# A graph layer on one core: the iota of the right one-hot and the ones of the left one-hot read from PSUM

## The chip, the cores and the metric

The kernel runs on one core of one Trainium2 chip. The metric is device microseconds of one execution; the time before is the median of three runs. All durations of single instructions come from one profiled execution.

## The reference

Two layers of a gated graph convolution over 3125 nodes with 128 features and 50000 edges with 64 features. The edges are sorted by their target `dst`.

```python
h = relu(layernorm(x))
for Wf, bf, Ws, bs, gamma, beta, rmean, rvar in two layers:
    z = concat([h[dst], h[src], edge_attr])          # 50000 x 320
    msg = sigmoid(z @ Wf + bf) * softplus(z @ Ws + bs)
    summed = segment_sum(msg, dst)
    cnt = segment_sum(ones, dst)
    out = summed / maximum(cnt, 1)
    h = (out - rmean) * rsqrt(rvar + 1e-5) * gamma + beta + h
return x + h
```

## The kernel before

The product of z with the weights is split. For every node two rows of 256 are computed once per layer and stored in device memory: `a_table` (the part that belongs to a target) and `b_table` (the part that belongs to a source). What remains per edge is one row of each table, plus the product of the edge's own 64 features.

The edges are worked off in 98 quads per layer (196 in all; a number m counts through both layers, n within one). A quad is four tiles of 128 edges, in two groups of two tiles; since edges are sorted, the targets of a group lie within a window of 64 nodes.

- POOL (GpSimd) issues, per tile, one indirect DMA (line 504) that gathers 128 rows of `b_table` by `src_i` into a ring of 12 slots of four tiles. It waits for a slot to be free (`z_ready` of the quad 12 before), which is all that holds it inside a layer. The last quad of a layer has three tiles, so a layer has 391 gathers.
- SP loads the edge features into the lower half of `left` and the window of 64 rows of `a_table` into `right`. ScalarE's queue loads `dst_b`, the targets of a quad's edges, repeated on 64 partitions.
- VectorE makes the *left one-hot* (`lefts`, line 1025, two instructions per quad): it compares `dst_b` with the partition's target number and multiplies with a block of ones that lies in PSUM. It makes the *right one-hot* (`hots`, line 1035, one per quad): it compares `iota_f` (0 to 63, repeated over four tiles) with `rel` (each edge's place in its window, repeated 64 times). Both operands of the latter are in SBUF.
- PE multiplies `left` (one-hot and edge features) with `right` (window and weights) into `ps_z` (line 621). VectorE adds the gathered rows (`add_z`, line 976), which needs the product and the gather. ScalarE works out exponentials and logarithms (lines 783 to 790), VectorE bounds and multiplies (985, 997), and PE sums the messages by the right one-hot into `ps_s` (644; in layer 0 also the counts, 629). VectorE adds the sums to `acc` (1004).

`ps_s` is two PSUM banks of 512 columns, used by quads of even and odd number. A quad's sums and counts take columns 0 to 255. Columns 256 to 511 hold the ones (rows 0 to 63), written anew by VectorE at the start of a layer (`fast`, line 1042); towards the end of layer 0, when all one-hots of the layer are made, the counts of its last two quads go there.

The order on VectorE is written out by hand: in step n it does `add_z(n)`, then, for the quads named in `DUE`, work on 128 nodes that are complete (lines 931 to 958), then `bound` and `multiply` of quad n-1, `add_quad` of n-2 in two halves, with `lefts` of n+2 between them, and `hots` of n+2 last. `hots` and `lefts` of quad m read the bank of quad m-2, whose sums `add_quad` has just taken. Between the layers, the tables of layer 1 are completed and stored before its first gather.

Of the kernel before, what the change touches and what calls it, by code (L numbers as in the profile page):

```python
# [33 lines left out]
P = 128  # L34
# [7 lines left out]
TQ = 4  # L42
QE = TQ * P
QUADS = -(-N_EDGES // QE)
# [4 lines left out]
TG = TQ // GQ  # L49
GROUPS = QUADS * GQ  # L50
W = 64
SL = 12
HS = 6
# [5 lines left out]
TP = 5  # L59
TURN_N = CH // TP  # L60
SQ = 32
ONES = 512 - TG * P
LAST = N_NODES // P
BNS = 6
LN_EPS = 1e-5
# [31 lines left out]
def build(nc, x, src_cols, dst_cols, dst_row, dst_first, edge_t, w_node_in, w_edge_in, bias_in, bn_in, out):  # L97
    ctx = ExitStack()
    with ctx:
        def sb(name, shape, dt=F32):  # L100
            return ctx.enter_context(nc.sbuf_tensor(name, shape, dt))

        def ps(name, shape, dt=F32):
            return ctx.enter_context(nc.psum_tensor(name, shape, dt))

        def sem(name):
            return ctx.enter_context(nc.semaphore(name))
# [43 lines left out]
        iota_f = sb("iota_f", [P, P])  # L151
# [8 lines left out]
        hot = sb("hot", [P, HS, TQ, W])  # L160
# [28 lines left out]
        ps_s = [ps(f"ps_s{i}", [P, 512]) for i in range(2)]  # L189
# [23 lines left out]
        def groups(m):  # L213

            return [range(g * TG, min(g * TG + TG, tiles(m))) for g in range(GQ)]
# [62 lines left out]
        ones_ready = sem("ones_ready")  # L278
# [32 lines left out]
        def added(m, g):  # L311

            return GQ * m + g + 1 + (2 * GQ if m >= QUADS - 3 else 0)
# [241 lines left out]
        def _(pe):  # L555
# [54 lines left out]
            def layer(l, sorted_edges):  # L610
# [14 lines left out]
                def count_sums(m, g, to):  # L625

                    bits = hot[:, m % HS, :, :].bitcast(BF16).rearrange("p t (w two) -> p t w two", two=2)
                    for i, k in enumerate(groups(m)[g]):
                        mm = nc.tensor.matmul(to, ones_bf[:], bits[:, k, :, 1],  # L629
                                              start=i == 0, stop=i == len(groups(m)[g]) - 1)  # L630
                    return mm

                def sums(n):

                    m = n + l * QUADS
                    pe.wait_ge(msg_ready, m + 1)
                    if l == 0 and n == QUADS - 2:
                        pe.wait_ge(acc_done, added(m - 2, GQ - 1) + 2 * GQ)
                    elif m >= 2:
                        pe.wait_ge(acc_done, added(m - 2, GQ - 1))  # L640
                    to = ps_s[m % 2][:, 0:GQ * 2 * W].rearrange("p (g s w) -> p g s w", g=GQ, s=2)
                    for g in range(GQ):
                        for i, k in enumerate(groups(m)[g]):
                            mm = nc.tensor.matmul(to[:, g, 0, :], msg[:, m % 2, k, :], hot[:, m % HS, k, :],  # L644
                                                  start=i == 0, stop=i == len(groups(m)[g]) - 1)
                        if l == 0 and n < QUADS - 2:
                            mm = count_sums(m, g, to[:, g, 1, :])
                    if l == 0 and n == QUADS - 4:
                        pe.wait_ge(hots_ready, QUADS)
                        for g in range(GQ):  # L650
                            count_sums(QUADS - 2, g, ps_s[m % 2][:, ONES + g * W:ONES + (g + 1) * W])
                        for g in range(GQ):
                            mm = count_sums(QUADS - 1, g, ps_s[m % 2][:, ONES + (2 + g) * W:ONES + (3 + g) * W])
                    mm.then_inc(sums_mm, 1)

                def fast():
# [183 lines left out]
        def _(dve):  # L840
            done = [0]
# [119 lines left out]
            def layer(l, sorted_edges):  # L961
# [55 lines left out]
                def lefts(m):  # L1017

                    n = m % QUADS
                    dve.wait_ge(dst_in[m % ES], loads(m))  # L1020
                    if m >= ES:
                        dve.wait_ge(z_mm, m - ES + 1)
                    for g in range(GQ):
                        part = slice(g * TG * P, (g + 1) * TG * P)
                        nc.vector.scalar_tensor_tensor(left[0:W, m % ES, part], dst_b[:, m % ES, part],  # L1025
                                                       target[:, n * GQ + g:n * GQ + g + 1],
                                                       ps_s[m % 2][0:W, ONES:ONES + TG * P],
                                                       ALU.is_equal, ALU.mult)

                def hots(m):  # L1030

                    n = m % QUADS
                    if m >= HS:
                        dve.wait_ge(sums_mm, m - HS + 1)
                    nc.vector.tensor_tensor(  # L1035
                        hot[:, m % HS], iota_f[:, 0:W].unsqueeze(1).to_broadcast((P, TQ, W)),
                        rel[:, n * TQ:(n + 1) * TQ].unsqueeze(2).to_broadcast((P, TQ, W)),
                        ALU.is_equal).then_inc(hots_ready, 1)

                def fast():  # L1040
                    for i in range(2):
                        nc.vector.memset(ps_s[i][0:W, ONES:ONES + TG * P], 1.0).then_inc(ones_ready, 1)
                    dve.wait_ge(ones_ready, 2 * (l + 1))
                    for m in range(l * QUADS, l * QUADS + 2):
                        lefts(m)
                        hots(m)
                    for n in range(QUADS):
                        m = n + l * QUADS
                        add_z(n)
                        if n - 2 in range(QUADS - 4):  # L1050
                            window_rows(n - 2)
                        if n - 80 in range(4):
                            window_rows(QUADS - 4 + n - 80)
                        if l == 1 and n == 2:
                            dve.wait_ge(acc_zero, 2)
                        if l == 0 and n - 3 in DUE:
                            dve.wait_ge(acc_done, added(m - 3, GQ - 1))
                            turn_counts(DUE.index(n - 3), chunks(DUE.index(n - 3)))
                        if l == 0 and n - 4 in DUE:
                            mean_part(0, DUE.index(n - 4))  # L1060
                        if l == 1 and n - 3 in DUE:
                            dve.wait_ge(acc_done, added(m - 3, GQ - 1))
                            mean_part(1, DUE.index(n - 3))
                        if n >= 1:
                            bound(n - 1)
                        if l == 0 and n - 3 in DUE:
                            invert_counts(DUE.index(n - 3), chunks(DUE.index(n - 3)))
                        if l == 0 and n - 4 in DUE:
                            node_part_in(0, DUE.index(n - 4))
                        if l == 1 and n - 3 in DUE:  # L1070
                            node_part_in(1, DUE.index(n - 3))
                        if n >= 1:
                            multiply(n - 1)
                        if n >= 2:
                            add_quad(n - 2, 0)
                        if n + 2 < QUADS:
                            lefts(m + 2)
                        if n >= 2:
                            add_quad(n - 2, 1)
                        if n + 2 < QUADS:  # L1080
                            hots(m + 2)
                        if l == 0 and n == QUADS - 2:
                            done = added(m - 2, GQ - 1)
                            for i in range(2 * GQ):
                                add_sums(QUADS - 2 + i // GQ, i % GQ, 1,
                                         ps_s[m % 2][:, ONES + i * W:ONES + (i + 1) * W], done + i)

                    if l == 0:
                        dve.wait_ge(acc_done, added(QUADS - 3, GQ - 1))
                        turn_counts(SINGLE, rest)  # L1090
                    bound(QUADS - 1)
                    multiply(QUADS - 1)
                    if l == 0:
                        invert_counts(SINGLE, rest)
                    else:
                        dve.wait_ge(acc_done, added(2 * QUADS - 3, GQ - 1))
                    mean_part(l, SINGLE)
                    node_part_in(l, SINGLE)
                    for n in (QUADS - 2, QUADS - 1):
                        for g in range(GQ):  # L1100
                            add_quad(n, g)
                    dve.wait_ge(acc_done, added((l + 1) * QUADS - 1, GQ - 1))
                    mean_part(l, SINGLE + 1)
                    node_part_in(l, SINGLE + 1)
# [110 lines left out]
```

## Time and profile before

| | us |
|---|---|
| median of 3 runs | 1068.37 |
| lowest and highest of these | 1063.7, 1068.45 |
| the profiled execution, its own time | 1065.5 |
| its span, first to last instruction | 1063.7 |

Engines in the profile: PE is the matmul engine (PEld its weight loads), DVE is VectorE, ACT is ScalarE, POOL is GpSimd, SP the sync engine. L1035 is line 1035 of the kernel. A row "A <- B" in the waits says that A's engine sat idle until B was done; "issue" there means that the engine waited for nothing that the profile shows. A DMA that a wait needed but whose landing has no record of its own can also stand behind it. `work` and `gath_high` are the lower and the upper half of the gather's ring. Busy shares are averages over the span: they don't say which engine the others wait for.

### The profile page before, as it was taken

The page shows a single profiled execution, that of the slowest core. Times are in us where ns is not written, and L with a number is a line of the kernel's source. Part 1 is how long each engine was busy: PE and PEld are TensorE (multiplying, and loading weights), DVE is VectorE, ACT ScalarE, POOL GpSimd, SP SyncE. Part 2 cuts the span into 40 slices and gives each one's busy share as a digit, 9 for nine tenths or more (in the row PEclk, how much of TensorE's full clock was granted, in tenths as well). Part 3 has the DMA queues.
Part 4 walks back from the last instruction along what each step waited for, and adds up shares of the span by engine and source line. Part 5 has one row for each costly group of instructions (what it writes and reads, how often), then busy time and mean ns, then how long its engine had stood idle before and what let it go on. Part 6 is the DMA issues. An engine that isn't in the chain of part 4 may idle for free. (4 is left out here: it accounts for less than half of the span.)

```text
span 1063.7 us, 17738 instructions
## 1 busy us (share of the span) xinstructions
PE 804.5 (76%) x3844; PEld 628.3 (59%) x3844; DVE 863.8 (81%) x1863; ACT 583.6 (55%) x873; POOL 767.2 (72%) x821
## 2 busy tenths in 40 slices
PE   4687777867888888777758777777777877777775
PEld 3566555655666566555536556655555656656564
DVE  7679888878988979899866787778777888887886
ACT  4256555555655646566525555555555555555554
POOL 2677777777777777777727777777777777777773
PEclk9889889798878889999967887888888788888987
DMA  5967666666666667767636666666666666666662
GB/s 157 307 196 203 183 183 187 185 192 198 184 193 196 196 189 204 206 191 214 195 109 186 189 181 180 184 187 182 179 189 185 186 181 184 190 186 183 193 191 65
DMA packets 121842, 198.60 MB, mean 187 GB/s; under 512 B 26705, under 2 KB 71302, under 8 KB 121734
## 3 DMA queue, kind: packets, MB, share of 16 engines
q0 software_dynamic: 37536, 102.55, 34.1%
q1 hardware_dynamic: 68758, 69.59, 21.7%
q10 hardware_dynamic: 15440, 25.31, 7.9%
q8 instruction: 33, 0.54, 0.2%
q14 instruction: 75, 0.61, 0.2%
HBM read 182.63 MB, written 14.71 MB: 186 GB/s over the span
## 5 line engine op out<-in xcount | busy, mean ns | idle before, releaser
L621 PE MATMUL ps_z<-right,left 128*128 128x256 f32 x1564 | 481.9, 462 | 47.1 <-DVE hot L1035 26.7
L504 POOL DMA_INDIRECT work<-b_table,src_i x398 | 383.8, 964 | 130.0 <-issue 120.4
L504 POOL DMA_INDIRECT gath_high<-b_table,src_i x384 | 369.3, 962 | 117.1 <-issue 117.1
L783 ACT ACTIVATE work<-work 128x1024 f32<-128x1024 f32 x196 | 206.7, 1054 | 432.7 <-DVE work L976 419.9
L621 PEld LDWEIGHTS ps_z<-right,left 128*128 128x128 f32 x1564 | 342.2, 229 | 122.9 <-DVE hot L1035 40.9
L644 PE MATMUL ps_s<-hot,msg 128*128 128x64 f32 x1564 | 247.7, 303 | 190.6 <-DVE msg L997 190.3
L644 PEld LDWEIGHTS ps_s<-hot,msg 128*128 128x128 f32 x1564 | 226.2, 213 | 267.2 <-DVE msg L997 263.7
L976 DVE TENSOR_TENSOR work<-ps_z,work 128x1024 f32<-128x1024 f32 x100 | 121.5, 1215 | 80.2 <-issue 51.9
L976 DVE TENSOR_TENSOR work<-ps_z,gath_high 128x1024 f32<-128x1024 f32 x96 | 117.2, 1221 | 63.4 <-issue 55.5
L1025 DVE SCALAR_TENSOR_TENSOR left<-dst_b,target,ps_s 64x256 f32<-64x256 int32 x392 | 168.0, 466 | 0.1
L985 DVE SCALAR_TENSOR_TENSOR ps_t<-ps_t,work 128x512 f32<-128x512 f32 x196 | 136.5, 696 | 10.4 <-issue 4.6
L997 DVE TENSOR_TENSOR msg<-work,ps_t 128x512 f32<-128x512 f32 x196 | 133.3, 680 | 12.4 <-DVE ps_t L985 0.4
L787 ACT ACTIVATE work<-work 128x512 f32<-128x512 f32 x196 | 123.3, 629 | 6.2
L785 ACT ACTIVATE work<-work 128x512 f32<-128x512 f32 x196 | 123.2, 629 | 6.2
L790 ACT ACTIVATE ps_t<-work 128x512 f32<-128x512 f32 x196 | 114.2, 582 | 2.6 <-DVE msg L997 2.5
L1004 DVE TENSOR_TENSOR acc<-acc,ps_s 128x64 f32 (+1 forms) x396 | 96.0, 243 | 4.0 <-DVE acc L1004 2.3
L1035 DVE TENSOR_TENSOR hot<-iota_f,rel 128x256 f32<-128x256 f32 x196 | 80.4, 410 | 0.0
L629 PE MATMUL ps_s<-hot,ones_bf 128*128 128x64 bf16 x391 | 45.2, 200 | 0.3 <-DVE hot L1035 0.3
L629 PEld LDWEIGHTS ps_s<-hot,ones_bf 128*128 128x128 bf16 x391 | 44.3, 135 | 0.4 <-DVE hot L1035 0.4
L594 PE MATMUL ps_n<-w_node,nodes_t 128*128 128x512 f32 x42 | 26.0, 703 | 0.0
L951 DVE SCALAR_TENSOR_TENSOR acc<-acc,bn_scale 128x128 f32<-128x128 f32 (+1 forms) x46 | 16.6, 362 | 8.0 <-issue 5.6
L584 PE MATMUL ps_z<-w_node,nodes_t 128*128 128x256 f32 x80 | 19.6, 389 | 0.0
(91 smaller groups left out, 249.2 us busy)
## 6 DMA issues: line engine op xcount, KB each, us to landing
left<-in_edge_t SPq DMA_DIRECT2D x196, 128.0 KB
right<-a_table SPq DMA_DIRECT2D x392, 64.0 KB
dst_b<-in_dst_row ACTq DMA_DIRECT2D x193, 128.0 KB
work<-b_table,src_i POOLq DMA_INDIRECT x398
gath_high<-b_table,src_i POOLq DMA_INDIRECT x384
b_table<-stage SPq DMA_DIRECT2D x21, 128.0 KB
a_table<-stage SPq DMA_DIRECT2D x21, 128.0 KB
b_table<-work SPq DMA_DIRECT2D x4, 640.0 KB, 3.4
```

The costliest lines, as they stand in the source:

```text
L504: nc.gpsimd.indirect_dma_start(gath(m % SL)[:, k, :], None, b_tables[l], bass.IndirectOffsetOnAxis(ap=src_i[:, t:t + 1], axis=0)).then_inc ...
L621: mm = nc.tensor.matmul(ps_z[m % 2][:, k, :], left[:, m % ES, k * P:(k + 1) * P], right[:, m % ES, k // TG, :], start=True, stop=True)
L644: mm = nc.tensor.matmul(to[:, g, 0, :], msg[:, m % 2, k, :], hot[:, m % HS, k, :], start=i == 0, stop=i == len(groups(m)[g]) - 1)
L783: nc.scalar.activation(lnz[:, h, 0:t], z[:, h, 0:t], ACT.Exp).then_inc(exp_ready, 1)
L785: nc.scalar.activation(gate[:, h, 0:t], lnz[:, h, 0:t, 0:F], ACT.Ln, bias=1.0).then_inc(ln_gate, 1)
L787: nc.scalar.activation(gate[:, h, 0:t], gate[:, h, 0:t], ACT.Exp, scale=-1.0).then_inc(gate_ready, 1)
L790: nc.scalar.activation(ps_soft[:, 0:t], lnz[:, h, 0:t, F:Z], ACT.Ln, bias=1.0).then_inc(ln_ready, 1)
L976: nc.vector.tensor_tensor(z[:, m % 2, 0:t], ps_z[m % 2][:, 0:t], gath(m % SL)[:, 0:t], ALU.add).then_inc(z_ready, 1)
L985: nc.vector.scalar_tensor_tensor(ps_soft[:, 0:t], ps_soft[:, 0:t], CAP, z[:, h, 0:t, F:Z], ALU.min, ALU.max).then_inc(soft_ready, 1)
L997: nc.vector.tensor_tensor(msg[:, h, 0:t], gate[:, h, 0:t], ps_soft[:, 0:t], ALU.mult).then_inc(msg_ready, 1)
L1004: nc.vector.tensor_tensor(there, there, frm, ALU.add).then_inc(acc_done, 1)
L1025: nc.vector.scalar_tensor_tensor(left[0:W, m % ES, part], dst_b[:, m % ES, part], target[:, n * GQ + g:n * GQ + g + 1], ps_s[m % 2][0:W, O ...
```

## The change

The block of 64 x 256 ones in each bank becomes one column of ones (column 511), which the left one-hot reads 256 times by a step of zero. Columns 320 to 383 of each bank get a copy of the iota, on all 128 partitions, and the right one-hot reads that copy in place of `iota_f` in SBUF. The counts at the end of layer 0 keep their columns, 256 to 511, now written as `2 * P`.

```diff
-ONES = 512 - TG * P
+ONES = 511
+IOTA = 320
...
-                            count_sums(QUADS - 2, g, ps_s[m % 2][:, ONES + g * W:ONES + (g + 1) * W])
+                            count_sums(QUADS - 2, g, ps_s[m % 2][:, 2 * P + g * W:2 * P + (g + 1) * W])
...
                         nc.vector.scalar_tensor_tensor(left[0:W, m % ES, part], dst_b[:, m % ES, part],
                                                        target[:, n * GQ + g:n * GQ + g + 1],
-                                                       ps_s[m % 2][0:W, ONES:ONES + TG * P],
+                                                       ps_s[m % 2][0:W, ONES:ONES + 1].to_broadcast((W, TG * P)),
                                                        ALU.is_equal, ALU.mult)
...
                     nc.vector.tensor_tensor(
-                        hot[:, m % HS], iota_f[:, 0:W].unsqueeze(1).to_broadcast((P, TQ, W)),
+                        hot[:, m % HS], ps_s[m % 2][:, IOTA:IOTA + W].unsqueeze(1).to_broadcast((P, TQ, W)),
                         rel[:, n * TQ:(n + 1) * TQ].unsqueeze(2).to_broadcast((P, TQ, W)),
                         ALU.is_equal).then_inc(hots_ready, 1)
...
                     for i in range(2):
-                        nc.vector.memset(ps_s[i][0:W, ONES:ONES + TG * P], 1.0).then_inc(ones_ready, 1)
+                        nc.vector.memset(ps_s[i][0:W, ONES:ONES + 1], 1.0)
+                        nc.vector.tensor_copy(ps_s[i][:, IOTA:IOTA + W], iota_f[:, 0:W]).then_inc(ones_ready, 1)
```

The other uses of `ONES` for the counts (the second `count_sums` and `add_sums`) change to `2 * P` in the same way.

## Rows read from the trace of the kernel before

**Rows 1.** The page, part 1: busy us, share of span, instructions.

```profile
PE 804.5 (76%) x3844; PEld 628.3 (59%) x3844; DVE 863.8 (81%) x1863; ACT 583.6 (55%) x873; POOL 767.2 (72%) x821
```

**Rows 2.** The page, part 5: POOL's groups, busy us, mean ns of one.

```profile
L504 POOL DMA_INDIRECT work<-b_table,src_i x398 | 383.8, 964 | 130.0 <-issue 120.4
...
L504 POOL DMA_INDIRECT gath_high<-b_table,src_i x384 | 369.3, 962 | 117.1 <-issue 117.1
```

**Rows 3.** Waits of POOL: total us, times, longest us.

```profile
POOL work L504 <- issue: 120.4, 395, 0.3
...
POOL work L504 <- DVE work L976: 0.3, 1, 0.3
```

**Rows 4.** Line L504: duration in ns, min/median/max.

```profile
L504 POOL DMA_INDIRECT work<-b_table,src_i x398: 942/949/1297, 36.9 to 1047.0; - x199
```

**Rows 5.** Timeline of POOL: layer 0's first and last gather, layer 1's first.

```profile
36.95 1.30 POOL L504 DMA_INDIRECT work<-b_table,src_i  x1 [6.14 <-DMA b_table<-work]
...
531.78 0.95 POOL L504 DMA_INDIRECT work<-b_table,src_i  x1 [0.30 <-issue]
552.92 1.04 POOL L504 DMA_INDIRECT work<-b_table,src_i  x1 [3.16 <-DMA b_table<-work]
```

**Rows 6.** Waits of the whole program: VectorE before L976.

```profile
DVE work L976 <- issue: 107.4, 123, 3.3
...
DVE work L976 <- PE ps_z L621: 34.6, 12, 8.9
```

**Rows 7.** Timeline: the last gather of quad 130, a later gather, and L976.

```profile
718.56 0.95 POOL L504 DMA_INDIRECT gath_high<-b_table,src_i  x1 [0.30 <-issue]
...
721.06 0.94 POOL L504 DMA_INDIRECT gath_high<-b_table,src_i  x1 [0.30 <-issue]
...
721.35 1.22 DVE L976 TENSOR_TENSOR work<-ps_z,gath_high 128x1024 f32<-128x1024 f32 x1 [0.33 <-issue]
```

**Rows 8.** Timeline of POOL and VectorE: gathers beside L1035.

```profile
48.49 0.41 DVE L1035 TENSOR_TENSOR hot<-iota_f,rel 128x256 f32<-128x256 f32 x1
48.58 1.14 POOL L504 DMA_INDIRECT work<-b_table,src_i  x1 [0.30 <-issue]
...
401.29 0.41 DVE L1035 TENSOR_TENSOR hot<-iota_f,rel 128x256 f32<-128x256 f32 x1
401.87 0.95 POOL L504 DMA_INDIRECT work<-b_table,src_i  x1 [0.30 <-issue]
...
751.33 0.41 DVE L1035 TENSOR_TENSOR hot<-iota_f,rel 128x256 f32<-128x256 f32 x1
751.33 1.24 POOL L504 DMA_INDIRECT work<-b_table,src_i  x1 [0.30 <-issue]
...
1044.48 0.97 POOL L504 DMA_INDIRECT work<-b_table,src_i  x1 [0.30 <-issue]
1044.70 0.41 DVE L1035 TENSOR_TENSOR hot<-iota_f,rel 128x256 f32<-128x256 f32 x1
```

**Rows 9.** Timeline: a gather beside L951.

```profile
426.08 1.09 POOL L504 DMA_INDIRECT work<-b_table,src_i  x1 [0.30 <-issue]
426.01 0.34 DVE L951 SCALAR_TENSOR_TENSOR acc<-acc,bn_scale 128x128 f32<-128x128 f32 x1
```

**Rows 10.** Groups by line and shape, VectorE: busy us, mean ns.

```profile
L1025 DVE SCALAR_TENSOR_TENSOR left<-dst_b,target,ps_s 64x256 f32<-64x256 int32 x392 | 168.0, 466 | 0.1
...
L1035 DVE TENSOR_TENSOR hot<-iota_f,rel 128x256 f32<-128x256 f32 x196 | 80.4, 410 | 0.0
...
L922 DVE TENSOR_TENSOR work<-ps_z,bias 128x256 f32 x20 | 8.1, 424 | 2.2 <-PE ps_z L584 1.7
```

**Rows 11.** Timeline of VectorE: two early L976, and layer 1's first.

```profile
64.49 1.21 DVE L976 TENSOR_TENSOR work<-ps_z,work 128x1024 f32<-128x1024 f32 x1
...
68.53 1.21 DVE L976 TENSOR_TENSOR work<-ps_z,work 128x1024 f32<-128x1024 f32 x1
...
563.42 1.23 DVE L976 TENSOR_TENSOR work<-ps_z,work 128x1024 f32<-128x1024 f32 x1 [8.39 <-PE ps_z L621]
```

More of the change, by code:

```diff
@@ L650, in sums @@
                         for g in range(GQ):
-                            count_sums(QUADS - 2, g, ps_s[m % 2][:, ONES + g * W:ONES + (g + 1) * W])
+                            count_sums(QUADS - 2, g, ps_s[m % 2][:, 2 * P + g * W:2 * P + (g + 1) * W])
                         for g in range(GQ):
-                            mm = count_sums(QUADS - 1, g, ps_s[m % 2][:, ONES + (2 + g) * W:ONES + (3 + g) * W])
+                            mm = count_sums(QUADS - 1, g, ps_s[m % 2][:, 2 * P + (2 + g) * W:2 * P + (3 + g) * W])
                     mm.then_inc(sums_mm, 1)
@@ L1085, in fast @@
                                 add_sums(QUADS - 2 + i // GQ, i % GQ, 1,
-                                         ps_s[m % 2][:, ONES + i * W:ONES + (i + 1) * W], done + i)
+                                         ps_s[m % 2][:, 2 * P + i * W:2 * P + (i + 1) * W], done + i)
                     if l == 0:
```

## The prediction

> **What bounds the kernel now.** I read the page's busy shares first, then its costliest groups with the waits of POOL, then the timelines of POOL and VectorE side by side. The shares point at VectorE (863.8 us, 81%) ahead of PE (76%) and POOL (72%) [rows 1]. That is misleading. POOL's 782 gathers (L504) are 383.8 + 369.3 = 753.1 us of busy time, and in front of each lies a gap called "issue", in which the engine waits for nothing the profile shows: 120.4 + 117.1 = 237.5 us in 779 gaps, 0.305 us each [rows 2]. POOL waited for VectorE to free a buffer 0.3 us in all [rows 3]. So POOL issues gathers back to back from the first one of each layer: layer 0 runs from 36.95 to 532.73, layer 1 from 552.92 to the end of the last gather, which starts at 1047.0 [rows 4, 5]. That is 496 + 495 us of the 1063.7, and 5.06 us per quad of four gathers.
>
> VectorE follows. Where it has data in stock it needs 4.04 us per quad (two L976 in a row at 64.49 and 68.53) [rows 11], one microsecond less than POOL; the rest it waits at L976, 107.4 us as "issue" [rows 6]. Of the semaphores that L976 waits for, PE has a row of its own; what is left is the landing of the gathers. Quad 130 shows it: its last gather ends at 718.56 + 0.95 = 719.51 and L976 starts at 721.35 after 0.33 us of idling, 1.84 us later [rows 7]. Over both layers, once VectorE has caught up in the first dozen quads of layer 0, this lag mostly stays between 1.8 and 3.5 us and does not grow: POOL sets the pace, and time taken out of POOL's chain comes out of the end.
>
> **What the change can take out of that chain.** The gathers are not equally long: median 949 ns, longest 1297 [rows 4]. Going through all 782 in the timeline, 695 last 0.94 to 0.96 us (mean 0.948) and 87 last 0.97 or more. All lengthening together is 753.1 - 782 x 0.948 = 11.8 us. The 87 were set beside VectorE's timeline:
> - 75 of them have an L1035 (the right one-hot, iota and rel, both in SBUF) that starts either 0.27 to 0 us before the gather or 0.22 to 0.44 us into it. The first is the gather at 48.58, the last that at 1044.48; the gather at 751.33 starts together with an L1035 and lasts 1.24 [rows 8].
> - Inside both windows the gather grows one for one with the start of L1035: an L1035 at -0.09 gives 1.14, at 0.00 gives 1.24, at +0.22 gives 0.97 [rows 8]. So the gather has two moments at which it stands still until L1035 has finished reading. An L1035 elsewhere costs nothing: the one at 401.29 has ended before the next gather starts, and that gather lasts 0.95 [rows 8].
> - 10 have an L951 or L958 beside them, the other frequent instructions with two SBUF tensors, as the gather at 426.08 (1.09) [rows 9]; together 0.9 us.
> - The two others are the first gathers of the layers, 1.30 and 1.04 [rows 5]; 0.35 and 0.1 us.
>
> This leaves 11.8 - 0.9 - 0.45 = 10.45 us for L1035: 75 gathers by 0.139 us.
>
> What VectorE reads half from PSUM doesn't delay a gather. L976 (ps_z and one SBUF tile) lies over the gather at 721.06 for most of its length, and that lasts 0.94 [rows 7]; the same holds wherever L976, L985, L997 or L1004 is the only company. After the change L1035 has the operand form of L976: first tensor in PSUM, second in SBUF. So its 75 collisions go: -10.45 us.
>
> The Trainium skill ("SBUF — State Buffer", section "Who interferes with whom") speaks against this gain: it infers that a tensor_tensor takes only the read interface of the port pair that VectorE and GpSimd share, while generating a gather's descriptors needs the write interface. By that rule L1035 delays no gather, and the sum would be 0 in place of -10.45. The one-for-one growth in the rows above contradicts it for these gathers.
>
> **The other terms.**
> - L1035 itself: 410 ns now. Lower end 410 (the PSUM read costs nothing), upper end 424, an equally wide tensor_tensor with its first input in PSUM, L922 [rows 10]. I take 424: 196 x 0.014 = 2.7 us on VectorE, inside its 107.4 us of waiting [rows 6]; without that cover it would be 2.7 us on the end.
> - The left one-hots, L1025, 392 at 466 ns [rows 10], already read PSUM; new is that one column is repeated by a zero step. The trace has no zero-step read of PSUM. The nearest row is L1035, whose rel is repeated 64 times by a zero step in SBUF: 410 ns, no longer than the 424 of L922 that repeats nothing [rows 10]. I take 0. If it saves something the gain is on VectorE and waits at L976; if it costs x per left, it is hidden while 4.04 + 2x stays under POOL's 4 x (0.948 + 0.305) = 5.01 us, so up to x = 0.48.
> - The set-up per layer: two memsets of 256 columns become two of one column and two copies of 64 columns. Each of the new instructions I bound by 0 and by 0.42, L922's length [rows 10]: at most 4 x 0.42 = 1.7 us per layer. They stand ahead of the first lefts and hots; the first L976 of layer 1 idles 8.39 us for PE [rows 11] and layer 0's is the 8.9 us wait [rows 6]. POOL doesn't wait for them (its first gathers wait for the table's store [rows 5]). I take 0.
> - No wait is added in the loop, no DMA moves, and no queue is passed. L1035 for quad m+2 reads the bank of quad m, whose sums VectorE has just added up, and PE by then writes the other bank.
>
> **Sum.** The profiled execution took 1065.5 us (span 1063.7 and 1.8 around it): 1065.5 - 10.45 = 1055.0 us. That execution lies 2.9 under the median of the three runs shown, 1068.37, and 1.8 over the fastest. Where L1035 falls relative to a gather is chance, so the runs may differ just by their collisions; after the change they should meet at the same floor, so I don't scale to the median. What would be late next is still POOL: 391 x 1.253 = 490 us per layer, against 4.04 + 0.014 us x 98 = 397 of VectorE's own.
>
> **The rivals.**
> - *The remaining collisions grow.* L951 and L958 move against the gathers once L1035 no longer pushes POOL. There are 92; at the 0.14 us of the gather at 426.08 each [rows 9] they would cost 13 us instead of 0.9, which ends at 1067. For it: the two lie close together, so both can hit. Against: 10 of 92 hit now, and nothing locks the two engines. A part of it, say a third, gives 1059.
> - *The change doesn't do what it says*: the gather stands still because of something else that comes with L1035 (its release of PE, say), or descriptor writing is what collides. Then 11.8 us stay and the time is 1065 to 1066. Against it: L951 releases only VectorE's own L958, and it delays gathers too. The skill's rule quoted above would end here.
> - *Slower: the zero step in PSUM is read at a fraction of the rate.* Place: both lefts of each quad; it decides from x = 0.48 us on, where VectorE becomes the bound. No row has such a price; at two and a half times the present length (x = 0.7, an estimate) a quad takes 4.04 + 1.4 = 5.44 us against 5.06, and the time is 1065.5 + 196 x 0.38 = 1140. Against it: the zero-step read in SBUF costs nothing.
>
> **How the numbers follow.** Forecast 0.80 (1051 to 1058: the sum, with 2.7 us if L1035's growth shows, and a few us for the layers' ends); growing collisions 0.08; no effect 0.07; slower 0.05. The range 1051 to 1061 holds the first case and most of the second. About 0.5% (5.3 us) is what a measurement of this kernel can tell from no change. Faster by more than that: 0.80 and most of the second case, 0.86; within it 0.09; slower 0.05.
>
> **What would show it.** Right: L504's longest outside the first gathers near 1.1, its mean near 950 ns in place of 963, about a dozen gathers of 0.97 or more in place of 87; layer 0's last gather starting about 5 us earlier; the lag of L976 behind its quad's last gather unchanged; VectorE's wait at L976 about 10 to 13 us shorter; L1035 at 410 to 424 and L1025 at 466. Wrong: gathers still lengthened where L1035 starts, L1025 beyond 0.9 us, or POOL shorter and L976's lag longer by as much.

## The result, and the profile after

Before 1067.01 us (median of 4 runs, 1063.7 to 1068.45), after 1051.52 us (4 runs, 1050.41 to 1054.82): ratio 0.9875, 95% interval 0.9851 to 0.9899. Measured once more on another occasion the pair was 1063.35 and 1050.77, ratio 0.9886 (0.9869 to 0.9904). The medians differ by 15.5 and 12.6 us; forecast were a gain of 10.45 us, and 1055.0 with a range of 1051 to 1061. The median lies 0.5 us inside the low end of that range, and one of the four executions falls below it. One execution in an experiment further down (the spare of 512 with one SBUF input, median 1060.61 us) took 1614.91 us for a reason that is not known; without it that median is 1059.97.

The profiled execution after took 1051.47 us, with a span of 1049.7: 14.0 us less than the one before. The busy shares hardly move (page of the kernel after, parts 1 and 5; compare [rows 1, 2]):

```profile
PE 797.4 (76%) x3844; PEld 626.2 (60%) x3844; DVE 861.7 (82%) x1867; ACT 583.6 (56%) x873; POOL 754.3 (72%) x821
...
L505 POOL DMA_INDIRECT work<-b_table,src_i x398 | 377.0, 947 | 130.4 <-issue 118.2
L505 POOL DMA_INDIRECT gath_high<-b_table,src_i x384 | 363.3, 946 | 117.0 <-issue 116.7
```

VectorE's busy time falls by 2.1 us only and its share even rises. What falls is the gathers' busy time on POOL: 753.1 to 740.3 us. Line 505 of the kernel after by itself (min/median/max in ns; line 504 before [rows 4]):

```profile
L505 POOL DMA_INDIRECT work<-b_table,src_i x398: 942/946/1297, 36.9 to 1033.5; - x199
L505 POOL DMA_INDIRECT gath_high<-b_table,src_i x384: 942/946/1042, 67.3 to 1014.7; - x192
```

The median gather is nearly what it was; the long ones are gone. The 1297 is the first gather of layer 0, as before. In the timeline 9 gathers last 0.97 us or more, where there were 87; 8 of these have an L952 or L959 (L951, L958 before) beside them. What a right one-hot does now at the two bad places (timeline of the kernel after):

```profile
88.40 0.41 DVE L1036 TENSOR_TENSOR hot<-ps_s,rel 128x256 f32<-128x256 f32 x1
88.52 0.95 POOL L505 DMA_INDIRECT gath_high<-b_table,src_i  x1 [0.30 <-issue]
...
293.61 0.95 POOL L505 DMA_INDIRECT work<-b_table,src_i  x1 [0.30 <-issue]
294.00 0.41 DVE L1036 TENSOR_TENSOR hot<-ps_s,rel 128x256 f32<-128x256 f32 x1
```

One starts 0.12 us before a gather, the other 0.39 us into one; by the pattern of before [rows 8] these gathers would have lasted about 1.1 us. Both last 0.95.

Where the 14.0 us went from is read from the ends of the gathers' two chains (timeline of POOL, kernel after; compare [rows 5]):

```profile
36.91 1.30 POOL L505 DMA_INDIRECT work<-b_table,src_i  x1 [6.32 <-DMA b_table<-work]
...
525.05 0.95 POOL L505 DMA_INDIRECT work<-b_table,src_i  x1 [0.30 <-issue]
545.72 0.95 POOL L505 DMA_INDIRECT work<-b_table,src_i  x1 [3.46 <-DMA b_table<-work]
...
1033.49 0.95 POOL L505 DMA_INDIRECT work<-b_table,src_i  x1 [0.30 <-issue]
```

- Layer 0, first to last gather: 494.83 to 488.14, 6.7 us less. Layer 1 (its last gather began at 1047.01 before): 494.09 to 487.77, 6.3 less. Together 13.0.
- From layer 0's last gather to layer 1's first: 21.14 to 20.67, 0.5 less. From the last gather to the end of the span: 16.69 to 16.21, 0.5 less.

Of the 13.0 in the chains, 10.45 are the 75 collisions, 0.4 fewer or milder other ones (the first gather of layer 1, L951 and L958). The remaining 2.1 us are in every step: the start-to-start time of gathers that nothing lengthens is 1.2526 us in the execution before and 1.2500 in the one after, times 780. The experiments show below that this part is not the change's.

VectorE's waits before the add of a quad (L977; L976 before [rows 6]) and the two one-hots [rows 10] in the kernel after:

```profile
DVE work L977 <- issue: 100.1, 111, 2.5
...
DVE work L977 <- PE ps_z L622: 30.2, 13, 9.5
```

```profile
L1026 DVE SCALAR_TENSOR_TENSOR left<-dst_b,target,ps_s 64x256 f32<-64x256 int32 x392 | 168.0, 465 | 0.1
...
L1036 DVE TENSOR_TENSOR hot<-ps_s,rel 128x256 f32<-128x256 f32 x196 | 79.9, 408 | 0.0
```

VectorE waits 11.7 us less here (7.3 and 4.4), close to the 13.0 by which POOL's chains got shorter. Neither one-hot has become longer.

### The profile page after: what moved, and what is told of

It reads as the page before. It is cut to its first block and busy times, and to the rows that moved or that the text cites. A ratio compares the mean times of both kernels' runs of the same rounds, so it can differ in the third digit from the quotient of the medians.

```text
span 1049.7 us, 17742 instructions
## 1 busy us (share of the span) xinstructions
PE 797.4 (76%) x3844; PEld 626.2 (60%) x3844; DVE 861.7 (82%) x1867; ACT 583.6 (56%) x873; POOL 754.3 (72%) x821
## 5 line engine op out<-in xcount | busy, mean ns | idle before, releaser
L622 PE MATMUL ps_z<-right,left 128*128 128x256 f32 x1564 | 477.0, 459 | 46.5 <-DVE hot L1036 24.5
L505 POOL DMA_INDIRECT work<-b_table,src_i x398 | 377.0, 947 | 130.4 <-issue 118.2
L505 POOL DMA_INDIRECT gath_high<-b_table,src_i x384 | 363.3, 946 | 117.0 <-issue 116.7
L977 DVE TENSOR_TENSOR work<-ps_z,work 128x1024 f32<-128x1024 f32 x100 | 121.3, 1213 | 70.0 <-issue 47.2
L977 DVE TENSOR_TENSOR work<-ps_z,gath_high 128x1024 f32<-128x1024 f32 x96 | 117.1, 1220 | 61.5 <-issue 52.9
L986 DVE SCALAR_TENSOR_TENSOR ps_t<-ps_t,work 128x512 f32<-128x512 f32 x196 | 135.9, 693 | 10.1 <-issue 3.4
L1036 DVE TENSOR_TENSOR hot<-ps_s,rel 128x256 f32<-128x256 f32 x196 | 79.9, 408 | 0.0
L952 DVE SCALAR_TENSOR_TENSOR acc<-acc,bn_scale 128x128 f32<-128x128 f32 (+1 forms) x46 | 16.6, 361 | 8.1 <-issue 5.7
```

Source lines behind the costliest of these rows:

```text
L505: nc.gpsimd.indirect_dma_start(gath(m % SL)[:, k, :], None, b_tables[l], bass.IndirectOffsetOnAxis(ap=src_i[:, t:t + 1], axis=0)).then_inc ...
L622: mm = nc.tensor.matmul(ps_z[m % 2][:, k, :], left[:, m % ES, k * P:(k + 1) * P], right[:, m % ES, k // TG, :], start=True, stop=True)
L977: nc.vector.tensor_tensor(z[:, m % 2, 0:t], ps_z[m % 2][:, 0:t], gath(m % SL)[:, 0:t], ALU.add).then_inc(z_ready, 1)
L986: nc.vector.scalar_tensor_tensor(ps_soft[:, 0:t], ps_soft[:, 0:t], CAP, z[:, h, 0:t, F:Z], ALU.min, ALU.max).then_inc(soft_ready, 1)
```

## The experiments

The theory: POOL's back-to-back gathers set the time. A VectorE instruction with two SBUF inputs makes a gather stand still at either of two moments, and after the change the right one-hot is no longer such an instruction. Rivals: the left one-hot's single column has a part in it; the gather was delayed by what the right one-hot releases on PE; VectorE's length counts.

### The two halves of the change

Left half alone (diff to the kernel after):

```diff
-                        hot[:, m % HS], ps_s[m % 2][:, IOTA:IOTA + W].unsqueeze(1).to_broadcast((P, TQ, W)),
+                        hot[:, m % HS], iota_f[:, 0:W].unsqueeze(1).to_broadcast((P, TQ, W)),
```

> One half of the change alone: the left one-hot reads the single column of ones by a zero step, the right one-hot reads the iota in SBUF as before. Theory (the gain is that L1035 no longer stops a gather): about as before, 1062 to 1069 us, some 75 gathers of 0.97 us or more beside the right one-hot, L504 mean near 963 ns. Rival (the zero step, or the smaller set-up, brings part of it): 1050 to 1060 us, or lefts other than 466 ns.

Right half alone (diff to the kernel after; the left one-hot's operands are written as two tiles of 128):

```diff
-ONES = 511
-IOTA = 320
+ONES = 2 * P
+IOTA = 2 * P + P
...
-    ps_s[m % 2][0:W, ONES:ONES + 1].to_broadcast((W, TG * P)),
+    ps_s[m % 2][0:W, ONES:ONES + TG * P].rearrange("w (t e) -> w t e", t=TG)[:, 0:1, :].to_broadcast((W, TG, P)),
```

> The other half alone: the right one-hot reads the iota in PSUM; the left one-hot reads a block of 128 ones twice, no element repeated by a step of zero next to itself. Theory: the whole gain, 1049 to 1055 us, no gather lengthened beside the right one-hot. Rival (the single column matters): 1056 us or more.

Left alone: 1064.26 us against 1063.53 of before, ratio 1.0003 (0.9986 to 1.002). Right alone: 1053.36, ratio 0.9897 (0.9864 to 0.993). The gather's line, first in the kernel with the left half, then in that with the right half:

```profile
L505 POOL DMA_INDIRECT work<-b_table,src_i x398: 942/946/1297, 36.7 to 1044.1; - x199
L505 POOL DMA_INDIRECT gath_high<-b_table,src_i x384: 942/946/1191, 67.2 to 1025.0; - x192
```

```profile
L506 POOL DMA_INDIRECT work<-b_table,src_i x398: 942/946/1297, 37.9 to 1036.6; - x199
L506 POOL DMA_INDIRECT gath_high<-b_table,src_i x384: 942/946/1045, 68.2 to 1017.9; - x192
```

With the right one-hot in SBUF the long gathers are back (up to 1191 ns; 78 beside the one-hot in the timeline); with it in PSUM they are gone. The whole gain is the right half. The left half only makes room: before, a bank's 512 columns were full of sums and ones. And the kernel with the left half, which has all the collisions, has a median of 946 ns and an undisturbed step of 1.2501 us: the 2.1 us of "every step" above come and go without the change.

### The collision put back beside the one-hot

A spare instruction stands behind each right one-hot of the kernel after, once as the old one-hot (both inputs in SBUF, shown here), once with its iota from PSUM. No other engine waits for either; only VectorE's next spare does.

```diff
+                    if m:
+                        dve.wait_ge(spare_done, m)
+                    nc.vector.tensor_tensor(
+                        spare[:], iota_f[:, 0:W].unsqueeze(1).to_broadcast((P, 4, W)),
+                        rel[:, 0:4].unsqueeze(2).to_broadcast((P, 4, W)), ALU.is_equal).then_inc(spare_done, 1)
```

> The kernel after with a spare instruction behind each right one-hot: the old comparison of iota_f and rel, 256 wide, both in SBUF, into a tile that nobody reads and PE does not wait for. Theory (two SBUF inputs stop the gather, whoever waits for the result): starts spread evenly over a gather's 1.25 us, windows of 0.30 and 0.25 us before POOL's two moments, 196 x (0.30^2/2 + 0.25^2/2) / 1.25 = 12 us more than the kernel after: 1059 to 1066 us, with about 85 gathers of 0.97 us or more. Rival 1 (the gather was delayed by what the one-hot releases on PE): as after, 1050 to 1055. Rival 2 (VectorE's length counts): as long as the next kernel.

> The same spare instruction, of equal width and place, but with its iota from PSUM. Theory (POOL sets the pace and VectorE has a microsecond per quad to spare): 0.41 us more per quad on VectorE, 80 us of busy time in all, and no more than 2 us on the end: 1050 to 1055 us, at most about a dozen gathers of 0.97 us or more. Rival 2 (VectorE's length counts): the extra 80 us of work shows in the time, 1060 us or more.

With two SBUF inputs 1063.24 us, ratio 0.9993 to before (0.9975 to 1.001): the gain is gone; 76 gathers last 0.97 us or more, 60 of them beside the spare. With one 1051.33, ratio 0.9883 (0.9853 to 0.9912): it is whole, and of the nine gathers of 0.97 us or more none lies beside the spare. The medians differ by 11.9 us, where 12 were worked out from evenly spread starts. That agreement is partly luck: in the profiled execution the 60 collisions with the spare add up to 7.6 us. The step without collisions, 1.2513 us against 1.2500, adds 1.0 to the difference of the profiles, and the rest of it is in other collisions and at the ends of the layers. Their groups (VectorE, busy us, mean ns), waits and collisions, first with two SBUF inputs:

```profile
L1044 DVE TENSOR_TENSOR spare<-iota_f,rel 128x256 f32<-128x256 f32 x196 | 80.0, 408 | 0.0
...
DVE work L979 <- issue: 58.3, 78, 1.7
...
103.37 0.45 DVE L1044 TENSOR_TENSOR spare<-iota_f,rel 128x256 f32<-128x256 f32 x1
103.37 0.95 POOL L507 DMA_INDIRECT work<-b_table,src_i  x1 [0.31 <-issue]
...
210.32 1.14 POOL L507 DMA_INDIRECT gath_high<-b_table,src_i  x1 [0.30 <-issue]
210.72 0.41 DVE L1044 TENSOR_TENSOR spare<-iota_f,rel 128x256 f32<-128x256 f32 x1
```

then with one:

```profile
L1044 DVE TENSOR_TENSOR spare<-ps_s,rel 128x256 f32<-128x256 f32 x196 | 79.4, 405 | 0.0
...
DVE work L979 <- issue: 50.5, 73, 1.9
...
68.89 0.95 POOL L507 DMA_INDIRECT gath_high<-b_table,src_i  x1 [0.30 <-issue]
69.30 0.41 DVE L1044 TENSOR_TENSOR spare<-ps_s,rel 128x256 f32<-128x256 f32 x1
```

Both put 80 us of work on VectorE, and its wait for the gathers falls from 100.1 to 58.3 and 50.5 us. So VectorE's length is not what counts, nor is what the one-hot releases: the spare releases no other engine. Only the place of one operand differs. The pair at 103.37 shows the other direction: gather and spare start together, the gather goes first (0.95) and the spare waits (0.45 where 0.41 is usual). This happened to the old one-hot too: its longest was 472 ns, and 411 after.

### The suspected cost made larger

The spare 384 and 512 wide with two SBUF inputs, and 512 wide with one; the diff is as above with 6 or 8 in place of 4. The kernel after ran beside the two wide ones.

> The kernel after with a spare comparison twice as wide (512 elements, both inputs in SBUF) behind each right one-hot. Theory (a two-SBUF instruction holds POOL for as long as it reads, at either of two moments 0.45 us apart): the windows grow to 0.57 us before the first moment and the whole 0.45 us between the two, where the delay runs from 0.07 to 0.52; 196 x (0.57^2/2 + 0.45 x 0.295) / 1.25 = 46 us on POOL, so 1090 to 1100 us, four times the cost of the spare of half the width (12 us), with single gathers up to 1.5 us. Rival (a fixed price per collision, such as a restart of the gather): at most twice the 12 us, 1075 us or less.

> The same wide spare with its iota from PSUM. Theory: no gather is lengthened by it; what can show is VectorE's own length, 0.68 us more per quad: 4.04 + 0.68 stays under POOL's 5.0 us in most quads, but not in the last third of layer 0, where every second or third quad has up to 1.7 us of work on finished nodes: 1052 to 1065 us, L504 mean at 947 to 950 ns. Rival (VectorE's length is what counts): 0.68 x 196 = 133 us more, less its 100 us of waiting: 1080 us or more.

> The kernel after once more, beside the kernel before on this chip, to have its gain without the scatter between chips: by the theory 10 to 13 us, ratio 0.988 to 0.991, with POOL's unblocked step (gather and gap) 1.250 to 1.253 us in whichever execution is profiled.

> A spare comparison of 384 elements, both inputs in SBUF, between the two widths already run. With 256 elements a gather was 1.24 us plus the spare's start (counted from the gather's start) for starts of -0.30 to 0, and 0.755 plus the start for 0.20 to 0.45; with 512 it was 1.50 plus the start over the whole stretch of -0.55 to 0.45, which two independent stops don't give. Theory A (two independent stops, hold 0.43 us): 1.37 plus the start up to 0, 0.89 plus the start from 0.06 to 0.45, longest gather 1.37, some 25 us on POOL: about 1076 us. Theory B (an instruction that holds the port anywhere in the first 0.45 us and for long enough makes the gather do its first part over): 1.37 plus the start over the whole stretch from -0.43 to 0.45, longest gather 1.82, some 45 us: about 1096 us.

| spare | time, us | longest gather but the first, us | what the gathers of 0.97 us or more, but the first, last over 0.948, us |
|---|---|---|---|
| none (the kernel after) | 1050.77 | 1.07 | 0.4 |
| 512, one SBUF input | 1060.61 | 1.09 | 0.9 |
| 256, two SBUF inputs | 1063.24 | 1.21 | 9.0 |
| 384, two SBUF inputs | 1078.2 | 1.41 | 24 |
| 512, two SBUF inputs | 1128.82 | 1.94 | 77 |

The last two columns are from the timelines, 782 gathers each. The kernel before, measured beside them, took 1062.2 to 1063.5 us, so that the times may be compared to about 1 us.

At 384 the forecast of two independent stops holds: 24 us on the gathers where 25 were worked out, 1078.2 us where 1076 were. Starts of -0.03 and 0.43 us, counted from the gather's start, give (timeline, spare of 384):

```profile
939.45 0.54 DVE L1044 TENSOR_TENSOR spare<-iota_f,rel 128x384 f32<-128x384 f32 x1
939.48 1.34 POOL L507 DMA_INDIRECT work<-b_table,src_i  x1 [0.30 <-issue]
...
160.04 1.31 POOL L507 DMA_INDIRECT work<-b_table,src_i  x1 [0.30 <-issue]
160.47 0.54 DVE L1044 TENSOR_TENSOR spare<-iota_f,rel 128x384 f32<-128x384 f32 x1
```

That is 1.37 - 0.03 and 0.88 + 0.43. At 512 it doesn't hold: 1128.82 us, where 1090 to 1100 were expected. Before a gather's start the law is the same, but a spare that starts inside the first 0.45 us lengthens the gather by 0.48 us more than its own reading accounts for (timeline, spare of 512):

```profile
423.67 0.67 DVE L1044 TENSOR_TENSOR spare<-iota_f,rel 128x512 f32<-128x512 f32 x1
423.97 1.19 POOL L507 DMA_INDIRECT gath_high<-b_table,src_i  x1 [0.30 <-issue]
...
226.24 1.94 POOL L507 DMA_INDIRECT gath_high<-b_table,src_i  x1 [0.30 <-issue]
226.69 0.67 DVE L1044 TENSOR_TENSOR spare<-iota_f,rel 128x512 f32<-128x512 f32 x1
```

Starts of -0.30 and +0.45 both give 1.50 us plus the start (1.19 and 1.94), where two independent stops would give 1.02 + 0.45 = 1.47 for the second. Theory B, by which a gather does its first part over, gives the right length at 512, but at 384 it fits one gather only (a start of 0.05 gave 1.41), while nearly all from 0.09 to 0.43 follow theory A. What differs is that the 512-wide instruction holds on for 0.56 us (so long before a gather's start its window opens), longer than the 0.485 between the two moments, and the others (0.30 and 0.43) don't. Counted from the end of the VectorE instruction, a stopped gather ends 0.82 to 0.83 us later when the first moment stopped it and some 0.34 when the second did, at 256 and at 384 alike; at 512 it is 0.83 wherever the spare started (152 of the 164 gathers of 0.97 us or more), as if the gather went back to its first moment. But a long hold is not the only condition: a few gathers ended 0.82 to 0.83 us after a short instruction that had started 0.02 to 0.07 us into them, where most gathers are not delayed at all. One is this, beside L961 in the run of the 256-wide spare with one SBUF input (timeline); another in that run lasted 1.19, and one in the run with two SBUF inputs 1.18:

```profile
422.95 1.23 POOL L507 DMA_INDIRECT work<-b_table,src_i  x1 [0.30 <-issue]
423.02 0.33 DVE L961 SCALAR_TENSOR_TENSOR nodes_t<-acc,bn_shift,nodes_t 128x128 f32<-128x128 f32 x1
```

Why these gathers seem to do their first part again stays open; no run here looks inside a gather. The rival with a fixed price per collision, at most 1075 us, is refuted.

The wide spare with one SBUF input costs 9.8 us without lengthening the gathers. Its trace says where (POOL, last gather of layer 0 and first of layer 1; VectorE's wait):

```profile
526.62 0.95 POOL L507 DMA_INDIRECT work<-b_table,src_i  x1 [0.30 <-issue]
553.35 1.03 POOL L507 DMA_INDIRECT work<-b_table,src_i  x1 [3.35 <-DMA b_table<-work]
...
DVE work L979 <- issue: 21.8, 36, 2.3
```

Between them lie 26.7 us, against 20.6 in the profile of the kernel after that ran beside it: 6.1 us of the 9.4 by which the profiles' spans differ. VectorE has little waiting left (21.8 us) and falls behind late in layer 0, where the finished nodes add to its work; the add of layer 0's last quad starts 10.1 us after that quad's last gather ended, in place of 4.1. The rest is 2.5 us in the two chains, of which 2.0 are the step (1.2527 against 1.2502), and 0.9 at start and end. So VectorE is the next bound, at the end of layer 0 first.

## Why the prediction was right, and where it missed

- *POOL's chain bounds, VectorE follows.* Shown: 80 us more on VectorE without lengthened gathers cost nothing beyond the scatter (1051.33 us against 1051.52 and 1050.77); lengthened gathers took the whole gain back.
- *75 collisions with L1035, -10.45 us.* The mechanism is shown by the halves and by the spare. The growth is not quite one for one everywhere: three right one-hots that started 0.34 to 0.38 us into a gather left it at 0.95, and one that started 0.02 before it had to wait itself. The size is what one execution happened to have. Counted in the profiles, the collisions cost 10.4 us before, 10.4 in the kernel with the left half and 7.6 beside the spare; evenly spread starts give 12. The medians of the paired kernels differ by 10.2 (right half alone), 11.9 (spare) and 12.6 (the kernel after, second time), and these contain the scatter of the step too. So the term holds to some 2 us, and the runs do not show whether it is low.
- *The base, 1065.5.* The forecast left out that a step without collisions differs between executions, 1.2500 to 1.2527 us in the profiles here; over 780 steps that is 2.1 us, and the profile of before had the longer step. Together with 1.0 us at the layers' ends and 0.4 of other collisions this is why 1051.5 came and not 1055.0: a quarter of the 14.0 us between the two profiles is not the forecast's term, and that the median still fell inside the range, by 0.5 us, is in part luck.
- *The runs meet at one floor.* This step missed: after the change the runs still spread over 4.4 us (1050.41 to 1054.82), before over 4.75. So collisions were not all that made the runs differ.
- *L1035 at 424 ns.* It missed on the safe side: 408 after, 410 before. The lower end was right; the first PSUM input costs nothing here, and L922's 424 was no fair neighbour.
- *L1025 unchanged.* 465 ns after 466; the zero step in PSUM is free, and the slower rival with it is out.
- *The set-up is hidden.* The memsets and copies take 0.06 and 0.23 us each, under the bound of 0.42, and the first add of layer 0 starts at 57.92 (57.80 before), after 9.51 us of waiting for PE.
- *The lag of L976 unchanged.* In layer 1 yes (mean 2.4 us before, 2.5 after). In layer 0, from the thirteenth quad on, it rose from 2.7 to 3.4 on average, by a stretch late in the layer with up to 9 us that was made up again before the end (4.0 at the last quad, 4.7 before). In the second profile of the kernel after it averages 2.9 there and stays under 4.6, so that stretch comes and goes. It cost no time here, but the wide spare shows what it costs where it is not made up.
- *The rivals.* Other collisions didn't grow: 8 gathers with 0.56 us, where there were 10 with 0.9. The inference of the Trainium skill ("SBUF — State Buffer", section "Who interferes with whom") by which a tensor_tensor leaves descriptor generation alone is contradicted for these gathers: the same spare costs 11.9 us more with both inputs in SBUF. The same section says that a VectorE instruction with two SBUF inputs contends with a GpSimd instruction that reads SBUF; by that rule the trace agrees, if it is the reading of its indices from SBUF that holds a gather up, which no run here shows by itself.

## What to carry to other kernels

Where an engine issues back to back with a constant gap and never waits for a buffer, as POOL does here, it is the bound, whatever the busy shares say; look at the spread of its instruction's durations, and set the long ones beside what the other engines do at that moment. In this kernel a VectorE instruction with two SBUF inputs can stop GpSimd's gathers: give it one operand from PSUM, if a bank has room. Short ones cost less than in proportion: the gathers lost 9.0 us with a spare of 256 and 77 with one of 512, so two of 256 in place of one of 512 would cost them some 18 (an estimate from these two, not run). Size such a term both from the collisions counted in a trace and from the windows' width and the rate of starts; here the first gave 7.6 to 10.4 us and the second 12.

## What was not expected of the hardware

- A gather has two moments, 0.485 us apart, at which nearly all of its stops begin. A stop lasts until the other instruction has read, at most 0.30 us at 256 elements and 0.43 at 384. A reader of 0.56 us that starts between the two moments costs 0.48 us more than that, and a few shorter ones lengthened a gather by 0.23 to 0.28 us where two independent stops would cost nothing.
- It goes both ways: where the gather is first, VectorE waits (the right one-hot took up to 472 ns before, at most 411 after).
- A tensor_tensor of 256 elements takes 408 ns with one input in PSUM and 410 with none.
